# A new order of the operations inside a round of the second layer, on all queues

## The diff under test

All five lists of the second layer and `RING_ORDER` are written in a new order; `MAIN_ORDER`, `SIDE_ORDER`, the operations themselves, their shapes, the semaphores, the buffers and the first stage stay as they are. Some stages cross the end of the round and so carry another batch number (`part_1` of VectorE goes from `stage(2, ...)` at the end to `stage(1, ...)` near the start). The order was found by a search with durations read from the trace of this kernel and the time of all 16 batches as its measure.

```diff
@@ -814,16 +814,16 @@
 
         AHEAD, BEHIND = 3, 2
 
-        RING_ORDER = (("max", 0, 19), ("scores", -1, 21), ("scores", -1, 22), ("scores", -1, 23), ("scores", 0, 0),
-                      ("scores", 0, 1), ("max", 0, 20), ("scores", 0, 2), ("scores", 0, 3), ("max", 0, 21), ("scores", 0, 4),
-                      ("scores", 0, 5), ("split", 1, 0), ("split", 1, 1), ("scores", 0, 6), ("split", 1, 2), ("shift", 0, 1),
-                      ("max", 1, 0), ("max", 1, 1), ("max", 1, 2), ("scores", 0, 7), ("max", 1, 3), ("max", 1, 4),
-                      ("scores", 0, 8), ("max", 1, 5), ("scores", 0, 9), ("max", 1, 6), ("scores", 0, 10), ("split", 1, 3),
-                      ("max", 1, 7), ("scores", 0, 11), ("max", 1, 11), ("max", 1, 8), ("scores", 0, 12), ("scores", 0, 13),
-                      ("max", 1, 12), ("max", 1, 9), ("scores", 0, 14), ("scores", 0, 15), ("max", 1, 13), ("max", 1, 10),
-                      ("norm", 2, 0), ("max", 1, 14), ("scores", 0, 16), ("max", 1, 15), ("shift", 1, 0), ("max", 1, 16),
-                      ("scores", 0, 17), ("max", 1, 17), ("max", 1, 18), ("qkv", 2, 0), ("scores", 0, 18), ("qkv", 2, 1),
-                      ("scores", 0, 19), ("scores", 0, 20))
+        RING_ORDER = (("scores", -1, 20), ("scores", -1, 21), ("max", 0, 18), ("scores", -1, 22), ("scores", -1, 23),
+                      ("max", 0, 19), ("scores", 0, 0), ("scores", 0, 1), ("scores", 0, 2), ("scores", 0, 3), ("max", 0, 20),
+                      ("max", 0, 21), ("scores", 0, 4), ("split", 1, 0), ("split", 1, 1), ("split", 1, 2), ("scores", 0, 5),
+                      ("max", 1, 0), ("scores", 0, 6), ("max", 1, 1), ("max", 1, 2), ("max", 1, 3), ("shift", 0, 1), ("max", 1, 4),
+                      ("max", 1, 5), ("scores", 0, 7), ("max", 1, 6), ("scores", 0, 8), ("max", 1, 7), ("scores", 0, 9),
+                      ("max", 1, 8), ("split", 1, 3), ("max", 1, 9), ("scores", 0, 10), ("max", 1, 11), ("max", 1, 12),
+                      ("max", 1, 13), ("scores", 0, 11), ("scores", 0, 12), ("scores", 0, 13), ("scores", 0, 14), ("max", 1, 10),
+                      ("scores", 0, 15), ("scores", 0, 16), ("max", 1, 14), ("norm", 2, 0), ("max", 1, 15), ("scores", 0, 17),
+                      ("qkv", 2, 0), ("shift", 1, 0), ("qkv", 2, 1), ("max", 1, 16), ("scores", 0, 18), ("max", 1, 17),
+                      ("scores", 0, 19))
         MAIN_ORDER = (("rows", 2, 0), ("next", -2, 1), ("attn", 2, 0), ("up", 2, 0), ("up", 2, 2), ("down", 2, 0), ("next", 2, 0),
                       ("rows", -1, 1), ("attn", -1, 1), ("up", -1, 4), ("up", -1, 6), ("down", -1, 1))
         SIDE_ORDER = (("gather", -1, 2), ("pv", -1, 3), ("gather", -1, 3), ("output rows", -1, 0), ("out", -1, 0), ("up", 2, 1),
@@ -917,8 +917,8 @@
             def iteration(stage, i):
                 stage(5, load_later)
                 stage(-1, reload, 1)
+                stage(-2, store)
                 stage(0, shift, 1)
-                stage(-2, store)
                 stage(3, reload, 0)
                 stage(1, shift, 0)
@@ -1115,58 +1115,58 @@
                 nc.vector.tensor_tensor(chunks(X[:, b % XS]), ps[:, 1, :], chunks(X[:, b % XS]), ALU.add).then_inc(s_x3, 1)
 
             def iteration(stage, i):
+                stage(0, maximum, 1, 6)
+                stage(1, part_1)
+                stage(0, maximum, 1, 7)
+                stage(-1, keep_output, 2)
+                stage(0, maximum, 1, 8)
                 stage(-1, gather, 2)
                 stage(2, mlp_normal, 0)
+                stage(1, part_2)
                 stage(0, maximum, 1, 9)
-                stage(1, part_2)
+                stage(0, maximum, 1, 10)
                 stage(-1, keep_output, 3)
-                stage(0, maximum, 1, 10)
-                stage(-1, gather, 3)
                 stage(2, mlp_rows, 0)
                 if i == -2:
                     fill()
+                stage(1, keep_split, 0)
                 stage(-2, mlp_bias, 1)
+                stage(-1, gather, 3)
+                stage(1, keep_split, 2)
                 stage(0, shift, 1)
-                stage(1, keep_split, 0)
+                stage(1, maximum, 0, 0)
                 stage(-1, add)
-                stage(-1, mlp_stats, 1)
-                stage(1, keep_split, 2)
-                stage(1, maximum, 0, 0)
                 stage(1, maximum, 0, 1)
                 stage(1, maximum, 0, 2)
                 stage(1, maximum, 0, 3)
+                stage(-1, mlp_stats, 1)
                 stage(1, maximum, 0, 4)
                 stage(1, maximum, 0, 5)
+                stage(1, maximum, 0, 6)
+                stage(1, maximum, 0, 7)
+                stage(1, maximum, 0, 8)
                 stage(-1, mlp_normal, 1)
-                stage(1, maximum, 0, 6)
+                stage(1, maximum, 0, 9)
+                stage(2, mlp_bias, 0)
                 stage(-1, mlp_rows, 1)
-                stage(1, maximum, 0, 7)
+                stage(1, maximum, 1, 0)
+                stage(1, maximum, 1, 1)
                 stage(0, keep_output, 0)
-                stage(2, mlp_bias, 0)
+                stage(1, maximum, 1, 2)
+                stage(2, row_norm_stats)
                 stage(0, gather, 0)
-                stage(1, maximum, 1, 0)
-                stage(1, maximum, 0, 8)
-                stage(2, row_norm_stats)
-                stage(1, maximum, 1, 1)
-                stage(1, maximum, 0, 9)
+                stage(1, maximum, 0, 10)
+                stage(1, shift, 0)
                 stage(2, row_norm)
                 stage(0, keep_output, 1)
-                stage(1, maximum, 1, 2)
-                stage(1, maximum, 0, 10)
-                stage(1, shift, 0)
                 stage(1, maximum, 1, 3)
                 stage(1, maximum, 1, 4)
+                stage(3, mlp_stats, 0)
                 stage(0, gather, 1)
-                stage(1, maximum, 1, 5)
-                stage(1, maximum, 1, 6)
-                stage(1, maximum, 1, 7)
-                stage(3, mlp_stats, 0)
                 stage(2, rope, 0)
                 stage(2, rope, 1)
                 stage(2, rope_sum)
-                stage(1, maximum, 1, 8)
-                stage(0, keep_output, 2)
-                stage(2, part_1)
+                stage(1, maximum, 1, 5)
 
             flow(iteration)
@@ -1225,9 +1225,9 @@
                 stage(-1, mlp_scale, 1)
                 stage(-2, mlp_add, 1)
                 stage(0, causal_zeros, 2)
+                stage(2, mlp_add, 0)
                 stage(1, add_bias)
                 stage(0, causal_zeros, 3)
-                stage(2, mlp_add, 0)
                 stage(2, norm_scale)
 
             flow(iteration)
@@ -1323,57 +1323,57 @@
             def iteration(stage, i):
                 if i == -2:
                     act.wait_ge(s_fill, 3 + NC)
+                stage(-2, mlp_gelu, 1, 2)
+                stage(1, keep_v, 1)
+                stage(0, shift, 0)
+                stage(-2, mlp_gelu, 1, 3)
                 stage(-1, probabilities, 18)
-                stage(1, keep_v, 1)
+                stage(1, part_1)
                 stage(-1, probabilities, 19)
                 stage(-1, probabilities, 20)
                 stage(-1, probabilities, 21)
-                stage(1, part_1)
                 stage(-1, probabilities, 22)
                 stage(-1, probabilities, 23)
+                stage(1, part_2)
                 stage(0, probabilities, 0)
                 stage(0, probabilities, 1)
-                stage(1, part_2)
+                stage(0, probabilities, 2)
                 stage(-2, mlp_keep_down, 1)
-                stage(0, probabilities, 2)
                 stage(0, probabilities, 3)
+                stage(1, part_3)
                 stage(2, mlp_keep_rows, 0)
-                stage(1, part_3)
                 stage(0, probabilities, 4)
+                stage(1, keep_split, 1)
                 stage(0, probabilities, 5)
                 stage(-1, output_rows)
-                stage(1, keep_split, 1)
                 stage(2, mlp_keep_attn, 0)
                 stage(0, probabilities, 6)
                 stage(2, mlp_gelu, 0, 0)
+                stage(-2, mlp_gelu_out, 1)
                 stage(2, mlp_gelu, 0, 1)
                 stage(2, mlp_gelu, 0, 2)
                 stage(0, shift, 1)
                 stage(2, mlp_gelu, 0, 3)
                 stage(0, probabilities, 7)
-                stage(-2, mlp_gelu_out, 1)
                 stage(0, probabilities, 8)
                 stage(0, probabilities, 9)
                 stage(2, mlp_keep_down, 0)
+                stage(1, keep_split, 3)
                 stage(0, probabilities, 10)
-                stage(1, keep_split, 3)
-                stage(0, probabilities, 11)
                 stage(2, mlp_gelu_out, 0)
                 stage(-1, mlp_keep_rows, 1)
+                stage(0, probabilities, 11)
                 stage(0, probabilities, 12)
+                stage(-1, mlp_keep_attn, 1)
```

(138 more changed lines are left out.)

## What the kernel has to compute

```python
x = x + _L0_attn_a_ref(_layernorm(x), ...)     # linear attention, 16 heads: the first stage of the kernel
x = x + _L0_ffn_ref(_layernorm(x), ...)        # MLP "0" of a batch, expert b % 8
x = x + _L0_attn_b_ref(_layernorm(x), ...)     # causal softmax attention, 16 heads of 8
...
def _L0_ffn_ref(x, ...):
    x_attn = _layernorm(x_flat, ln_g, ln_b) @ attn_w + attn_b + x_flat
    g = x_attn.reshape(MICRO_BATCHES, E, tpe, Dx)
    h = gelu(einsum('metd,edf->metf', g, w1) + b1)          # 128 -> 512
    y = einsum('metf,efd->metd', h, w2) + b2                # 512 -> 128
    out = gelu(y @ next_w + next_b)
...
def _L0_attn_b_ref(x, ...):
    Q, K, V = split(x @ w_qkv); Q, K = apply_rope(Q), apply_rope(K)
    attn = softmax(where(causal, einsum('bqhd,bkhd->bhqk', Q, K) * scale, -1e9))
    return einsum('bhqk,bkhd->bqhd', attn, V) @ w_proj + b_proj
```

## The kernel as it stood

| | before |
|---|---|
| median of 3 runs | 2555.96 us (2552.23 to 2567.09) |
| the profiled execution | 2559.7 us, span 2558.0 us |
| mean granted TensorE clock | 0.968 |
| busy, of the span: PE / VectorE / ScalarE / GpSimd | 91% / 74% / 67% / 48% |
| instructions of PE / VectorE / ScalarE / GpSimd | 44225 / 3499 / 1973 / 984 |
| DMA | 48.46 MB, mean 19 GB/s |

### Its profile

The page is one execution under the profiler, slowest core; times in us unless marked ns, Lnnn a source line. Parts: engine busy times, 40 slices in busy tenths (PEclk is TensorE's granted clock), DMA queues, the critical chain, the costliest instruction groups (busy, mean ns, idle before and its releaser), DMA issues. The chain is left out here.

```text
span 2558.0 us, 99413 instructions
## 1 busy us (share of the span) xinstructions
PE 2339.4 (91%) x44225; PEld 1488.6 (58%) x44225; DVE 1899.9 (74%) x3499; ACT 1702.1 (67%) x1973; POOL 1216.7 (48%) x984
## 2 busy tenths in 40 slices
PE   5999999989999998999999737899999999999986
PEld 3677767766667776776777614444444444444442
DVE  5777767767777776777777537788888888888871
ACT  4666566655666665666666314688888888888874
POOL 5566656656656665666666311333333333333331
PEclk8999999999999999999999867999999999999998
DMA  2000000000000000000000010001100001000000
GB/s 49 13 13 13 11 12 12 13 14 11 12 12 13 13 12 14 11 13 12 13 12 23 25 30 5 23 23 34 32 27 27 27 27 32 23 23 28 18 20 16
DMA packets 73837, 48.46 MB, mean 19 GB/s; under 512 B 8075, under 2 KB 69174, under 8 KB 73398
## 3 DMA queue, kind: packets, MB, share of 16 engines
q1 hardware_dynamic: 73398, 41.95, 5.7%
HBM read 32.77 MB, written 8.39 MB: 16 GB/s over the span
## 5 line engine op out<-in xcount | busy, mean ns | idle before, releaser
L1080 DVE TENSOR_REDUCE b_nm<-b_ps 128x2 f32<-128x1024 f32 (+2 forms) x352 | 385.5, 1120 | 73.7 <-PE b_ps L1483 72.8
L518 PE MATMUL a_ps<-a_wqkv,a_xnT 128*128 128x512 f32 x768 | 385.1, 625 | 2.5 <-issue 1.8
L1316 ACT ACTIVATE b_PT<-b_ps 128x1024 f32<-128x1024 f32 (+1 forms) x384 | 325.0, 881 | 40.1 <-PE b_ps L1504 38.7
L1200 POOL TENSOR_SCALAR_AFFINE_SELECT b_PT<-b_PT 128x768 f32<-128x768 f32 x128 | 137.9, 1077 | 382.2 <-ACT b_PT L1316 382.2
L391 POOL TENSOR_TENSOR a_rc<-a_rc,a_rn 128x1024 f32<-128x1024 f32 x128 | 304.1, 2376 | 32.8 <-DVE a_rn L295 32.8
L348 DVE TENSOR_TENSOR a_mem<-a_ps,a_mem 128x1040 f32<-128x1040 f32 x128 | 158.9, 1241 | 194.4 <-PE a_ps L596 194.4
L542 PE MATMUL a_ps<-a_mem,a_sT 64*32 64x65 f32 x16384 | 215.6, 226 | 30.2 <-issue 26.0
L542 PEld LDWEIGHTS a_ps<-a_mem,a_sT 64*32 64x32 f32 x16384 | 179.9, 106 | 63.2 <-issue 47.8
L462 ACT ACTIVATE a_kT<-a_ps 64x1024 f32<-64x1024 f32 x128 | 130.2, 1018 | 109.7 <-PE a_ps L506 109.0
L518 PEld LDWEIGHTS a_ps<-a_wqkv,a_xnT 128*128 128x128 f32 x768 | 134.1, 194 | 112.9 <-issue 100.9
L319 DVE STREAM_TRANSPOSE a_pT<-a_pn 32x512 f32<-32x512 f32 x256 | 179.3, 700 | 3.5 <-POOL a_pn L404 0.9
(11 more groups left out here) (160 smaller groups left out, 5368.5 us busy)
## 6 DMA issues: line engine op xcount, KB each, us to landing
b_w<-in_L_ffn_w_dram SPq DMA_DIRECT2D x64, 256.0 KB, 3.1
a_xin<-in_L_attn_a_x_dram SPq DMA_DIRECT2D x64, 64.0 KB
a_xres<-in_L_attn_a_x_dram SPq DMA_DIRECT2D x64, 64.0 KB
x_dram<-a_xout SPq DMA_DIRECT2D x64, 64.0 KB
b_x<-x_dram SPq DMA_DIRECT2D x16, 256.0 KB, 2.9
out_dram<-b_x SPq DMA_DIRECT2D x16, 256.0 KB, 2.5
a_wqkv<-in_L_attn_a_w_qkv_dram SPq DMA_DIRECT2D x4, 256.0 KB, 5.6
b_QT<-b_mT SPq DMA_DIRECT2D x64, 12.0 KB
```

The lines of the kernel that those rows point to most:

```text
L518: last = nc.tensor.matmul(ps[:, b0 + j, :], xnT[:], wq[:, c:c + 512], start=True, stop=True)
L1080: nc.vector.tensor_reduce(nm[:, 0, c, h:h + 2 * np_].rearrange("p (h b) -> p b h", b=2), S, AX.X, ALU.max, negate=True).then_inc(s_Sc[half ...
L1316: nc.scalar.activation(PT[:, G % 2, h:h + 2, PT_AT[k]:PT_AT[k] + w], ps[:, b0:b0 + 2, 0:w], ACT.Exp, scale=float(DB) ** -0.5).then_inc(s_T ...
```

## Timing with the edit

Run time went down by 0.56%.

Over 8 runs each the kernel went from a median of 2554.06 us to 2539.00 us: the ratio is 0.9944, 95% interval 0.9919 to 0.9969, or 8 to 21 us less. The forecast was 2520 us, 36 us less than the 2556 us it started from. The direction held; the gain between the medians, 15 us, was less than half of it.

The account below looks back on a forecast made before the run. The round was taken as set by how the TensorE, VectorE and ScalarE lists interlock; 2.0 to 2.5 us a round, 32 to 40 us over 16 rounds, gave 2556 - 36 = 2520 us, range 2482 to 2560.

Parts of the forecast that it names:

- Two table loads off the chain, so 2.0 to 2.5 us a round: Second layer, ScalarE: two of ten table loads, 1.283 us each, leave the chain; 2.0 to 2.5 us a round saved.
- TensorE's own work may hold the round at 58 us or more: Second layer: TensorE's own work, not separable from its stalls, may hold the 60 us round at 58 us or more.
- The VectorE run that makes the split operands starts later, so TensorE gets banks freed earlier: VectorE run on the chain at 2121.08 now starts behind next-round row maxima, freeing scores and maxima banks earlier; no size.
- Nothing from start and end: Start and end of the kernel: no gain counted; the 32 to 40 us come from the 16 rounds.
- A wait of TensorE for a bank that is read late: Strongest opposite case: TensorE held for a late-read bank, 1.5 us more per round than saved, about 2580 us; slower 0.13.
- VectorE's rest: Second layer: VectorE keeps its 52 us of work in each 60 us round, a floor for this change.

## Review

### Why the prediction was right in direction and too large

**The main cause: TensorE's own list fills the round.** Before the change TensorE was busy 58.91 us of a 60.02 us round, and only the 1.11 us it stood idle could be won by relieving others. With every table load taken out of the changed kernel (Identity in place of Gelu), which takes 9.9 us a round off ScalarE, the round still took 59.42 us of 59.82; with all ten taken out of the kernel before, 12.9 us off ScalarE, it took 59.06 of 60.02. With TensorE's mask matmuls taken out of the changed kernel instead, its busy time fell by 2.54 us a round and the round by 2.01. So relief of ScalarE and VectorE found little to give, and the kernel gained 15 us between the medians, and not 36.

**Two table loads off the chain, so 2.0 to 2.5 us a round: the step that failed.** The forecast took two loads that stood on the chain of waits and counted nearly their whole length as time off the round. The loads did go, ten to eight, 1.283 us each. But that chain was a near tie: behind it TensorE's queue was short of filling the round by 1.11 us, and of that TensorE waited for ScalarE only 0.50 us a round. Even all ten loads taken out of the old kernel gave 0.96 us. Moving the one outer Gelu next to the others, alone and in the old kernel, took 2.77 us off ScalarE and 0.16 us off the round (60.02 to 59.86); the whole reordering took 0.20 us. The 32 to 40 us forecast over the rounds came out as 3.4 us.

**"TensorE's own work may hold the round at 58 us or more": right, and wrongly used as a side risk.** The row that said it was there: 78.52 of 80 us busy. It was discounted because the ends of matmuls are modelled. In this kernel the modelled busy time was nearly the bound: the old order relieved of all loads ran in 59.06 us, the new in 59.42, both just above their busy time (58.47 and 59.27). It seems to hold a little waiting, for the relief took the old order's busy time itself from 58.91 to 58.47 us. The Trainium skill (Perfetto Trace Analysis, Identifying the Most-Contended Engine) says that matmul busy time is a poor measure of the distance to the roofline, and that TensorE's headroom is to be judged by the share of peak FLOPs and the share of weight loading. Here weight loading was busy 263.03 of 540.18 us in nine rounds of the kernel before, 49%, which taken by itself would promise room, with VectorE and ScalarE both busy 87%; the runs show that the list as written had next to none, so for the question "can relief of another engine shorten this round" the idle time of the matmul row was the reading that held. How far the work is from the array's peak is another question, and no run here settles it.

**"The VectorE run that makes the split operands starts later, so TensorE gets banks freed earlier": worth tenths at most.** Before, this run stood on the chain ahead of VectorE's reading of the attention outputs. The waits for VectorE in which TensorE stood idle were for those outputs and their transposes, not for banks of scores and maxima as forecast, and came to 0.42 us a round; in the changed kernel there are none. The step was not tried alone, and the forecast gave it no price.

**Not foreseen: the new TensorE list is itself longer.** It removed 0.73 us of waiting a round and gave 0.53 us back as busy time. It returns from bf16 to float32 36 times a round, the old one 30 times. In the kernel before, a group of mask matmuls took 0.095 us longer up to the next start where a float32 matmul followed than where a bf16 one did; six more such steps are 0.57 us, an estimate that has the size of the 0.53 seen. Four fewer returns, tried in the changed kernel by moving four float32 MLP matmuls next to others, cut the busy time by 0.45 us, 0.11 us each. The durations that the rows give one matmul thus depend on its neighbours, and a search that takes them as fixed can't see this.

**"Nothing from start and end": wrong.** About half of the gain that the traces show lies in filling the pipeline, from the end of the first layer to the first `o2T`: 4.7 of the 10.5 us by which the second layer was shorter in the profiled execution after. In the other profiled runs filling took 171 to 176 us with the new lists and 179 to 181 with the old ones, so this goes with the lists; which stage brings it was not isolated. The clock differs there too: 120 to 160 us after the end of the first layer TensorE's mean granted clock was 1.00 (the 2.4 GHz level throughout) in all five traces with the new lists, and 0.89 to 0.93 (part of the time at 1.2 GHz) in the three with the old ones. In the 40 us ahead of that TensorE was busy 26.6 us both in the kernel before and in the changed one. Whether the clock brings part of the gain is open. The 2.4 us at the end are inside the scatter of the runs (30.1 to 33.3 us), and not shown to be the change's. So the direction was right partly by luck: much of the gain came from where none was forecast.

**A wait of TensorE for a bank that is read late, feared for the new lists: it did not happen here, but it is real.** Putting four float32 matmuls next to others made the round 1.5 us longer, 61.34 us, through three waits of 0.6 to 0.7 us for banks that VectorE had not yet read. The new order avoids these: its waits on other engines come to 2.2 us in nine rounds, none of them for VectorE.

**VectorE's rest, "52 us of work, so nothing can take the round below that"**: it took 52.31 us a round before and 51.42 after, and was never the bound.

### What to carry to other kernels

Before pricing work that leaves one engine, subtract the busy time of the fullest engine from the round: that difference, here 1.11 of 60 us, is the size of what relief of the others can give, however long their pieces on the chain of waits are. It is a guide and not a strict bound, since the busy time with its modelled ends seems to hold some waiting: taking all table loads out of the old kernel gave 0.96 us, 0.44 of it out of busy time. When one engine is that full, what counts is its own list, and the order within it: what stands next to a matmul changes what it takes, and grouping to save that may turn into waits for banks. Look at filling and draining separately, since a new order of a pipeline may win more there than in its rounds.

### What the runs showed of the hardware

A float32 stretch between bf16 matmuls took longer than the same one among float32 matmuls: 1.09 against 0.90 us for the eight of the output projection, and 0.11 us for each return saved in the regrouped list. The step from bf16 to float32 alone shows in the starts: a group of mask matmuls took 0.095 us longer up to the next start ahead of a float32 matmul than ahead of a bf16 one (84 and 179 ns for four). Work can also hide behind work on the same engine: 128 mask matmuls with 4.32 us between their starts saved only 2.54 us of busy time when left out, the matmuls ahead of them then taking 1.84 us more, from start to start. A table load took 1.283 us in every row; the Trainium skill (ScalarE activation tables: per-element evaluation and per-set limits, What a function is on this engine) gives 1283 ns between functions of two sets, and this trace agrees. Identity, on the other hand, needed no load beside either Exp or Gelu: all 80 loads in eight rounds of the kernel before stand at the lines of Exp and Gelu, though Identity and Copy are used between them, and with Identity in place of Gelu the loads of the second layer's rounds were gone.
